# A graph recommender on one core: the sort's products over four interleaved 16-bit columns, rank picks split between three engines

## The chip, the cores and the metric

One core of a Trainium2 chip. The time is the device time of one execution in microseconds, of the slowest core, and here there is only one. Lower is better.

## What is computed

Two rounds of a weighted segment sum over 150,000 random edges of a graph with 12,501 nodes of 128 features, then 1,024 sessions of 50 items each, scored against all nodes:

```python
N = emb.shape[0]
h = emb
acc = emb
for _ in range(LAYERS):          # 2
    h = jax.ops.segment_sum(adj_val[:, None] * h[adj_col], adj_row, num_segments=N)
    acc = acc + h
graph_item_embs = acc / (LAYERS + 1)
combined = graph_item_embs[items] + item_features[items]
...
select = W_K * _l2norm(sess_emb)
scores = select @ _l2norm(graph_item_embs).T
```

All tensors are f32 or int32. The part from `combined` to `scores` (attention weights of each session, its mean, a gate, the product with all nodes) is not touched by the change.

## The kernel before

The edges come unsorted. They are read as 125 partitions of 1200 columns and sorted in five chunks (K = 5) of 240 columns by **bin**, a block of R = 256 target rows; there are NB = 49 bins. A chunk's sorted edges fill TG = 235 tiles of 128 edges; since a tile may hold edges of two bins, the table of (tile, bin) pairs has CAPS = 288 places, worked in 72 **quads** of W = 4. The place of an edge is a tile and a row in it.

**Rank.** `prep(k)` and `rank(k)` on VectorE split an edge into its fields, make one-hots over the 49 bins (L577), count with one scan over 11,760 columns (L583), and find each bin's base. The rank of an edge is its count plus the base of its bin; `pick` (L621) makes (count + base) x one-hot for each bin in f32, 49 instructions in a ring of BG = 7 buffers, and TensorE sums the 49 in PSUM with an f32 identity (L973). From the rank come the row `qf` and the tile `tf` of each edge. The sums for `tab` and `tab_s` (which bin and which gather slot a place of the table has) are made beside it.

**Permutation.** A **unit** is PW = 4 edge columns. `make_unit` on VectorE writes, for four columns at once, the one-hot of the row, `ohq` (L650, in bf16, compared with an f32 `qf` spread over 128 columns), four one-hots of the tile, `oht` (L653), and the product of `ohq` with the low part of the packed index, `ohi[.., 0:P]` (L657, factor in f32). ScalarE makes, one column at a time, the products with the index's high part (L1160) and with the three bf16 parts of the value (L1164), 16 activations a unit. In chunk 0 the high part and the first value part are made on GpSimd instead (L498). TensorE multiplies these five 128-column weights of each edge column with `oht` into two PSUM banks (L994, L997), 20 matmuls a unit. Four unit buffers stand in a ring, VectorE works AHEAD = 3 ahead, and it goes on past the last unit. `evacuate` takes the sorted indices and values out of PSUM.

**Apply.** GpSimd gathers the tiles' source rows by indirect DMA, one instruction a tile (L513), into a ring of GR = 16 groups of four tiles. A quad is eight f32 matmuls (L1034) of a gathered tile with `hot`, the one-hot of the edges' rows times their values, made by VectorE (L693) two quads ahead; VectorE adds the four products into the accumulator at the bin's place (L720), which it loads into four registers at the start of each quad. A quad waits for the group of its own number, if it is one of 59; the last 13 quads of a chunk wait for no gather. A slot is used again when the quad that can last need it is done, 12 quads after the group's own number at most. `s_add` tells TensorE that a quad's adds are done; VectorE waits for its last add before it raises it.

**Order.** Chunk 0: rank, then its 60 units alone. For each chunk k: the first hots, then prep and rank of k+1, then `merged`: three rounds of 16 quads of chunk k and 20 units of chunk k+1, then `evacuate` of k+1, then the other 24 quads of chunk k. The last chunk has quads alone. Layer 1's result goes to HBM, and layer 2 does the 360 quads of all chunks again, gathering from that result, with a small selection by VectorE in its first 50 iterations. Then follows the session part. Each engine has its instructions in this order; waits are on semaphores.

## Time and profile before

| | us |
|---|---|
| median of 3 runs | 4858.02 (4848.07 to 4860.58) |
| profiled execution | 4851.12 |
| its span, first to last instruction | 4849.4 |
| TensorE matmuls busy | 3210.6 (66%) |
| VectorE busy | 3612.7 (74%) |
| ScalarE busy | 1626.1 (34%) |
| GpSimd busy | 2926.4 (60%) |

PE is TensorE's matmul, PEld its weight load, DVE is VectorE, ACT ScalarE, POOL GpSimd, SP the engine that issues most plain DMAs. An instruction's time is from its start to its end; instructions of one engine overlap by some tens of nanoseconds, so the distance from start to start is shorter than the time of one. "issue" stands for time in which an engine waited for nothing that the profile shows. Shares of the whole span are means over stages with different limits; the stages are the rank (VectorE alone), the merged stage, quads alone, layer 2, and the session part from 4,090 us on.

### The profile page before, as it was taken

Reading aid. Unit: us, or ns where it says so; the run is one execution under the profiler, and the core shown is the slowest. Engines: PE = TensorE matmul, PEld = TensorE weight load, DVE = VectorE, ACT = ScalarE, POOL = GpSimd, SP = SyncE. Lnnn points to the kernel's source line nnn. Section 1 sums busy time; section 2 is a strip of 40 time slices with the busy share of each in tenths; the row PEclk is TensorE's granted clock in tenths of the full one; section 3 lists DMA queues with packets and bytes.
Section 4 is the critical chain, followed back from the end, with each engine's and each line's share of the span. In section 5 each row is a group of like instructions: output and inputs, shape, how many; then the busy total and the mean of one; then the engine's idle time right before and its main releaser. Section 6 shows DMA issues by size and latency. Waiting matters only on the chain.

```text
span 4849.4 us, 89364 instructions
## 1 busy us (share of the span) xinstructions
PE 3210.6 (66%) x20286; PEld 2623.2 (54%) x20287; DVE 3612.7 (74%) x10549; ACT 1626.1 (34%) x5249; POOL 2926.4 (60%) x2894
## 2 busy tenths in 40 slices
PE   3747874887488658865545565665555554577888
PEld 2536763776377547755544565555555554344444
DVE  8998988897899798876566676676766757355655
ACT  1636960993199139900000000000000002444543
POOL 2664667276537635676647757757677672774650
PEclk9989997998799879998778787887988977888989
DMA  0001111011101101123133212212122122798993
GB/s 8 0 12 30 46 44 39 14 47 45 28 24 46 47 13 35 44 69 87 46 103 82 53 41 53 52 42 52 47 52 53 47 52 71 50 84 113 132 124 137
DMA packets 150457, 262.72 MB, mean 54 GB/s; under 512 B 48559, under 2 KB 101086, under 8 KB 145086
## 3 DMA queue, kind: packets, MB, share of 16 engines
q0 software_dynamic: 88000, 180.40, 21.8%
q1 hardware_dynamic: 62206, 79.56, 4.6%
q8 instruction: 86, 1.41, 0.1%
q14 instruction: 165, 1.35, 0.1%
HBM read 195.73 MB, written 64.05 MB: 54 GB/s over the span
## 4 chain that ended last, share of the span: by engine, by line
issue 25%; DVE 18%; PE 16%; POOL 14%; ACT 14%; DMA 7%; DVEq 5%; ACTq 0%; SPq 0%; POOLq 0%
POOL arena L513 12%; ACT arena L1164 10%; PE ps_app L1034 9%; DMA scores<-arena 5%; DVE arena L720 5%; DVE arena L693 3%; ACT arena L1160 3%; DVE arena L583 3%; POOL arena L529 2%; PE ps_rank L973 2%; DVE arena L653 2%; PE ps_app L1074 2%; DVEq L712 2%; DVEq L693 1%; DMA arena<-h_rows,arena 1%
## 5 line engine op out<-in xcount | busy, mean ns | idle before, releaser
L1034 PE MATMUL ps_app<-arena 128*128 x11520 | 1721.7, 312 | 926.0 <-DVE arena L693 458.0
L1034 PEld LDWEIGHTS ps_app<-arena 128*128 128x128 f32 x11520 | 1604.6, 223 | 1037.0 <-issue 1030.7
L720 DVE TENSOR_TENSOR arena<-arena,ps_app 128x256 f32 x2880 | 1187.7, 412 | 820.9 <-PE ps_app L1034 653.3
L513 POOL DMA_INDIRECT arena<-in_emb,arena x1175 | 1264.3, 1076 | 831.3 <-PE ps_app L1034 479.8
L513 POOL DMA_INDIRECT arena<-h_rows,arena x1175 | 1116.2, 950 | 512.9 <-issue 341.6
L693 DVE TENSOR_SCALAR arena<-iota_r,arena 128x256 f32<-128x256 f32 x2928 | 1204.2, 412 | 0.6 <-DVE arena L763 0.2
L1164 ACT ACTIVATE arena<-arena 125x128 bf16<-125x128 bf16 x3360 | 1086.5, 394 | 154.9 <-DVE arena L657 154.9
L1187 ACT ACTIVATE arena<-arena 128x128 f32 x70 | 20.6, 296 | 2037.6 <-ACTq L1180 2036.2
L997 PE MATMUL ps_val<-arena 125*128 125x288 bf16 x3600 | 667.6, 296 | 0.0
L994 PE MATMUL ps_idx<-arena 125*128 125x288 bf16 x2400 | 512.9, 297 | 211.1 <-ACT arena L1164 211.1
L1160 ACT ACTIVATE arena<-arena 125x128 f16<-125x128 bf16 x960 | 378.9, 395 | 620.0 <-DVE arena L657 620.0
L529 POOL DMA_INDIRECT arena<-combined_rows,idx x400 | 387.7, 969 | 280.3 <-issue 117.3
L997 PEld LDWEIGHTS ps_val<-arena 125*128 125x128 bf16 x3600 | 363.8, 101 | 103.9
L994 PEld LDWEIGHTS ps_idx<-arena 125*128 125x128 f16 x2400 | 223.4, 101 | 317.9 <-ACT arena L1164 182.2
L653 DVE TENSOR_SCALAR arena<-iota_t,arena 125x288 bf16<-125x288 bf16 x1260 | 382.7, 365 | 0.0
L845 DVE SCALAR_TENSOR_TENSOR arena<-arena 128x128 f32<-128x128 f32 x736 | 210.4, 346 | 65.0 <-PE ps_val L1089 33.4
L1074 PE MATMUL ps_app<-arena 128*128 128x512 f32 (+1 forms) x400 | 209.9, 649 | 55.9 <-DVE arena L350 43.4
L498 POOL TENSOR_TENSOR arena<-arena 125x512 f16<-125x512 bf16 x120 | 139.0, 1177 | 152.4 <-DVE arena L657 152.4
L650 DVE TENSOR_TENSOR arena<-iota_q,arena 125x512 bf16<-125x512 bf16 x315 | 216.8, 688 | 1.6
L657 DVE TENSOR_TENSOR arena<-arena 125x512 f16<-125x512 bf16 x315 | 210.4, 668 | 0.0
L957 PE MATMUL ps_rank<-hist,ones_f 125*128 125x49 f32 x10 | 3.3, 427 | 254.6 <-DVEq L588 254.6
L1225 ACT ACTIVATE arena<-arena,gb 128x512 f32<-128x512 f32 (+1 forms) x104 | 73.4, 706 | 246.5 <-DVE arena L888 246.2
(178 smaller groups left out, 2087.4 us busy)
## 6 DMA issues: line engine op xcount, KB each, us to landing
scores<-arena SPq DMA_DIRECT2D x32, 1280.0 KB, 10.1
arena<-in_emb,arena POOLq DMA_INDIRECT x1175
arena<-h_rows,arena POOLq DMA_INDIRECT x1175
scores<-arena SPq DMA_DIRECT2D x8, 1130.5 KB, 18.8
arena<-combined_rows,idx POOLq DMA_INDIRECT x400, 11.9
h_rows<-arena SPq DMA_DIRECT2D x1, 6272.0 KB, 23.9
combined_rows<-arena SPq DMA_DIRECT2D x7, 896.0 KB, 8.6
arena<-in_emb SPq DMA_DIRECT2D x6, 896.0 KB
```

The source lines that it names most:

```text
L513: pool.indirect_dma_start(out=gath[:, at:at + D], out_offset=None, in_=table[:, :], in_offset=bass.IndirectOffsetOnAxis(ap=idx_s[:, TG0[k] ...
L529: pool.indirect_dma_start(out=seq[par][:, l, :], out_offset=None, in_=comb[:, :], in_offset=bass.IndirectOffsetOnAxis(ap=idx50[:, par, l:l ...
L650: dve.tensor_tensor(ohq[e, n], iota_q[e, :].unsqueeze(1).to_broadcast([EP, PW, P]), each(qf), ALU.is_equal).then_inc(s_q, 1)
L653: dve.tensor_scalar(oht[e, n, u, 0:cap], iota_t[e, 0:cap], tf[e, bass.ds(at0 + u, 1)], None, ALU.is_equal)
L693: return dve.tensor_scalar(hot[:, n, u, :], iota_r[:], row_s[:, at], val_s[:, at], ALU.is_equal, ALU.mult)
L720: ins = dve.tensor_tensor(part, part, ps_app[n][:, u, :], ALU.add)
L994: pe.matmul(ps_idx[:, 0:cap], ohi[0:EP, n, u, m * P:m * P + P], o, start=False, stop=False, skip_group_check=True)
L997: ins = pe.matmul(ps_val[:, 0:cap], ohv[0:EP, n, u, m * P:m * P + P], o, start=False, stop=False, skip_group_check=True)
L1034: ins = pe.matmul(ps_app[b][:, u, r * P:r * P + P], hot[:, b, u, r * P:r * P + P], gath[:, bass.ds(offs[u], D)], start=True, stop=True)
L1074: pe.matmul(ps_score[b][:, 0:w], sess_t[:, par, :], total[:, at:at + w], start=True, stop=True).then_inc(s_sc[b], 1)
L1160: act.activation(ohi[e, n, u, P:2 * P], ohq[e, n, u, :], ACT.Copy, scale=hi[e, at])
L1164: ins = act.activation(ohv[e, n, u, m * P:m * P + P], ohq[e, n, u, :], ACT.Copy, scale=v[e, at])
```

## The change

The one-hots and products of a unit are laid out with the four edge columns innermost: `[128, 4]` in place of `[4, 128]`, so that the factors of the four columns (`lo`, `hi`, `qf`, now 16 bit) are four adjacent elements that repeat over the 128 rows. The weights of one edge column are then every fourth element, for ScalarE, which reads and writes them one column at a time, and for TensorE, which loads them. VectorE makes the product with `hi` as well, in all chunks; ScalarE is left with three products a column (two in chunk 0), GpSimd with one, and both start behind the row one-hot and not behind the product with `lo`.

In the rank, VectorE multiplies the counts with the bins' one-hots in place, seven 16-bit products of 1680 columns; TensorE sums these 49 slices with a bf16 identity; the bases are picked on ScalarE (activation of the one-hot with the base as its scale, f32 out, ring of seven as before) and added by TensorE in f32. The rank is cut in two: `rank_first` (with `prep`) and `rank_rest`. Those of chunk 1 come behind chunk 0's `evacuate`; those of chunk k+2 stand ahead of and behind the last KEEP = 4 quads of chunk k, on VectorE and TensorE.

Units and hots beyond a chunk's end are no longer made. `s_add` is gone: TensorE waits on `s_acc`, and VectorE no longer waits for its last add at a quad's end. Bins are loaded eight registers at a time, for two quads, between an add and a hot of every second quad. Loops over the bins' one-hots and the last round of `merged` are written out. Five memsets at the start go; `mask` and `idx_f` move in the arena.

```diff
-        lo, hi, v1, v2, v3, qf, tf, t0, t1, pk = (view(CPAD, [CPAD], F32 if n < 7 else I32) for n in range(10))
+        v1, v2, v3, tf, t0, t1, pk = (view(CPAD, [CPAD], F32 if n < 4 else I32) for n in range(7))
+        lo, hi, qf = (view(CPAD // 2, [CPAD], dt) for dt in (F16, F16, BF16))
...
-        ohq = view(PR * PW * P // 2, [PR, PW, P], BF16)
-        ohi = view(PR * PW * 2 * P // 2, [PR, PW, 2 * P], F16)
-        ohv = view(PR * PW * 3 * P // 2, [PR, PW, 3 * P], BF16)
+        ohq = view(PR * PW * P // 2, [PR, P, PW], BF16)
+        ohi = view(PR * PW * 2 * P // 2, [PR, 2 * P, PW], F16)
+        ohv = view(PR * PW * 3 * P // 2, [PR, 3 * P, PW], BF16)
...
+            loop(eng, rounds - 1, one)
+            one(rounds - 1)
             if k + 1 < K:
                 for u in range(rounds * MIX, CHUNKS[k + 1] // PW):
                     perm_turn(k + 1, 0, u)
                 finish(k + 1)
             for q in range(rounds * TURN, QUADS[k]):
+                if q == QUADS[k] - KEEP and k + 2 < K:
+                    rank_first(k + 2)
                 apply_turn(k, 0, q)
+            if k + 2 < K:
+                rank_rest(k + 2)
...
-                pool.wait_ge(s_pd, i * PR + h + 1)
-                for dst, v in ((ohi[e, h, :, P:2 * P], hi), (ohv[e, h, :, 0:P], v1)):
-                    pool.tensor_tensor(dst, ohq[e, h], v[e, at].unsqueeze(2).to_broadcast([EP, PW, P]),
-                                       ALU.mult).then_inc(s_pp, 1)
+                pool.wait_ge(s_q, i * PR + h + 1)
+                pool.tensor_tensor(ohv[e, h, 0:P, :], ohq[e, h], v1[e, at].unsqueeze(1).to_broadcast([EP, P, PW]),
...
-            def rank(k):
+            def rank_first(k):
                 c, e = CHUNKS[k], slice(0, EP)
...
-                dve.wait_ge(s_oh, (k + 1) * NB)
+                prep(k)
+                for b in range(NB):
+                    ins = dve.tensor_scalar(oh2[:, b, :], binb[e, 0:c], iota_r[e, b:b + 1], None, ALU.is_equal)
...
+                for g in range(NB // BG):
+                    at = slice(g * BG * c, (g + 1) * BG * c)
+                    dve.tensor_tensor(seen[e, at], seen[e, at], oh[e, at], ALU.mult).then_inc(s_pick, 1)
                 dve.wait_ge(s_cum, k + 1)
...
                                            ALU.is_equal))
...
-                def pick(i):
-                    for u in range(BG):
-                        dve.wait_ge(s_pickf, k * NB + i * BG + u + 1)
-                        b = bass.ds(i * BG + u, 1)
-                        dve.scalar_tensor_tensor(out=picked[e, u, 0:c],
-                                                 in0=seen2[:, b, :].rearrange("p a c -> p (a c)"), scalar=base[e, b],
-                                                 in1=oh2[:, b, :].rearrange("p a c -> p (a c)"),
-                                                 op0=ALU.add, op1=ALU.mult).then_inc(s_pick, 1)
-                loop(dve, NB // BG, pick)
+            def rank_rest(k):
...
                 def each(v):
-                    return v[e, at].unsqueeze(2).to_broadcast([EP, PW, P])
-                dve.tensor_tensor(ohq[e, n], iota_q[e, :].unsqueeze(1).to_broadcast([EP, PW, P]), each(qf),
-                                  ALU.is_equal).then_inc(s_q, 1)
+                    return v[e, at].unsqueeze(1).to_broadcast([EP, P, PW])
+                dve.tensor_tensor(ohq[e, n], iota_q[e], each(qf), ALU.is_equal).then_inc(s_q, 1)
                 for u in range(PW):
                     dve.tensor_scalar(oht[e, n, u, 0:cap], iota_t[e, 0:cap], tf[e, bass.ds(at0 + u, 1)], None,
                                       ALU.is_equal)
                 dve.wait_ge(s_q, made)
-                dve.tensor_tensor(ohi[e, n, :, 0:P], ohq[e, n], each(lo), ALU.mult).then_inc(s_pd, 1)
+                dve.tensor_tensor(ohi[e, n, 0:P, :], ohq[e, n], each(lo), ALU.mult)
+                dve.tensor_tensor(ohi[e, n, P:2 * P, :], ohq[e, n], each(hi), ALU.mult).then_inc(s_pd, 1)
...
             def perm_turn(k, first, u):
...
+            def load_bins(t, pair):
+                dve.load(bins[pair % 2], tab[0:1, bass.ds(t, 2 * W)])
...
             def apply_turn(k, i, h):
...
-                done = mm_base[k] * W
...
+                done = mm_base[k] * W + ADDED
+                offs = [dve.snap(r, min_val=0, max_val=(NB - 1) * R)
+                        for r in bins[h // 2 % 2][n * W:n * W + W]]
+                ahead = not (isinstance(i, int) and i + h + 2 >= phases[k])
                 dve.wait_ge(s_mm, mm_base[k] + i + h + 1)
                 for u in range(W):
                     part = target(k)[:, bass.ds(offs[u], R)]
-                    dve.wait_ge(s_acc, 1 + done + i * W + h * W + u)
+                    dve.wait_ge(s_acc, done + i * W + h * W + u)
                     ins = dve.tensor_tensor(part, part, ps_app[n][:, u, :], ALU.add)
                     ins.then_inc(s_acc, 1)
-                    last = make_hot(t + 2 * W + u, n, u)
-                last.then_inc(s_hot, 1)
-                dve.wait_ge(s_acc, 1 + done + i * W + h * W + W)
-                dve.sem_inc(s_add, 1)
+                    if n and u == 1 and ahead:
+                        load_bins(t + W, h // 2 + 1)
+                    if ahead:
+                        last = make_hot(t + 2 * W + u, n, u)
+                if ahead:
+                    last.then_inc(s_hot, 1)
...
+            def rank_first(k):
...
+                dst = ps_rank[0][e, 0:c]
+                pe.matmul(dst, zero_b[:, e], iota_t[:, 0:c], start=True, stop=False, skip_group_check=True)
+                for b in range(NB):
+                    if b % BG == 0:
+                        pe.wait_ge(s_pick, k * (NB // BG) + b // BG + 1)
+                    pe.matmul(dst, ident_b[e, e], seen2[:, b, :], start=False, stop=False, skip_group_check=True)
...
+            def rank_rest(k):
...
-                def add_picks(i):
+                def add_bases(i):
                     for u in range(BG):
-                        pe.wait_ge(s_pick, k * NB + i * BG + u + 1)
+                        pe.wait_ge(s_based, k * NB + i * BG + u + 1)
...
+                loop(pe, NB // BG, add_bases)
...
                     for m in range(2):
-                        pe.matmul(ps_idx[:, 0:cap], ohi[0:EP, n, u, m * P:m * P + P], o,
+                        pe.matmul(ps_idx[:, 0:cap], ohi[0:EP, n, m * P:m * P + P, u], o,
...
-                        ins = pe.matmul(ps_val[:, 0:cap], ohv[0:EP, n, u, m * P:m * P + P], o,
+                        ins = pe.matmul(ps_val[:, 0:cap], ohv[0:EP, n, m * P:m * P + P, u], o,
...
-                pe.wait_ge(s_add, mm_base[ph] + at + i + h + 1)
+                pe.wait_ge(s_acc, ADDED + (mm_base[ph] + at + i + h - 1) * W)
...
+            def rank(k):
+                c, e = CHUNKS[k], slice(0, EP)
+                oh2 = oh[e, 0:NB * c].rearrange("p (b c) -> p b c", c=c)
+                act.wait_ge(s_base, k + 1)
+                def pick_bases(i):
+                    for u in range(BG):
+                        act.wait_ge(s_pickf, k * NB + i * BG + u + 1)
+                        b = bass.ds(i * BG + u, 1)
+                        act.activation(picked[e, u, 0:c], oh2[:, b, :].rearrange("p a c -> p (a c)"), ACT.Copy,
+                                       scale=base[e, b]).then_inc(s_based, 1)
+                loop(act, NB // BG, pick_bases)
...
                 n, e = h, slice(0, EP)
-                act.wait_ge(s_pd, made_base[k] + i * PR + h + 1)
+                act.wait_ge(s_q, unit_base[k] + i * PR + h + 1)
...
-                    if k:
-                        act.activation(ohi[e, n, u, P:2 * P], ohq[e, n, u, :], ACT.Copy, scale=hi[e, at])
                     for m, v in enumerate((v1, v2, v3)):
                         if k == 0 and m == 0:
                             continue
-                        ins = act.activation(ohv[e, n, u, m * P:m * P + P], ohq[e, n, u, :], ACT.Copy,
+                        ins = act.activation(ohv[e, n, m * P:m * P + P, u], ohq[e, n, :, u], ACT.Copy,
```

## Rows read from the trace of the kernel before

**Rows 1.** Windows: stretch, us, busy (count) PE, PEld, DVE, ACT, POOL, clock, DMA.

```profile
98.00:320.00 222.00, 160.24 (x1206) 114.26 (x1207) 221.25 (x378) 145.70 (x477) 137.95 (x120) 0.98 0.00 0
...
779.00:857.00 78.00, 27.62 (x128) 24.07 (x128) 71.47 (x152) 0.00 (x0) 46.90 (x25) 0.63 0.10 26
...
857.00:1147.00 290.00, 250.37 (x1958) 206.90 (x1959) 261.23 (x769) 280.46 (x960) 147.01 (x144) 0.95 0.13 34
...
2590.00:4090.00 1500.00, 892.83 (x5437) 822.89 (x5435) 1008.78 (x3442) 0.38 (x3) 1034.10 (x1089) 0.82 0.19 49
```

**Rows 2.** Timeline, chunk 0's permutation: start, us, engine, line, operation, count.

```profile
204.58 0.68 DVE L650 TENSOR_TENSOR arena<-iota_q,arena 125x512 bf16<-125x512 bf16 x1
...
204.83 2.32 POOL L498 TENSOR_TENSOR arena<-arena 125x512 f16<-125x512 bf16 x2 [1.27 <-DVE arena L657]
...
205.18 2.47 DVE L653 TENSOR_SCALAR arena<-iota_t,arena 125x288 bf16<-125x288 bf16 x4
...
208.18 0.68 DVE L650 TENSOR_TENSOR arena<-iota_q,arena 125x512 bf16<-125x512 bf16 x1
```

**Rows 3.** Timeline, merged stage of chunk 1.

```profile
1012.92 0.69 DVE L650 TENSOR_TENSOR arena<-iota_q,arena 125x512 bf16<-125x512 bf16 x1
...
1013.53 0.96 DVE L653 TENSOR_SCALAR arena<-iota_t,arena 125x288 bf16<-125x288 bf16 x4
...
1013.68 0.41 PE L994 MATMUL ps_idx<-arena 125*128 125x288 bf16 x2
...
1014.29 0.41 PE L994 MATMUL ps_idx<-arena 125*128 125x288 bf16 x2
...
1014.40 0.62 DVE L657 TENSOR_TENSOR arena<-arena 125x512 f16<-125x512 bf16 x1
...
1014.95 0.41 DVE L720 TENSOR_TENSOR arena<-arena,ps_app 128x256 f32 x1
...
1017.58 0.69 DVE L650 TENSOR_TENSOR arena<-iota_q,arena 125x512 bf16<-125x512 bf16 x1
```

**Rows 4.** Timeline, chunk 1 and layer 2; brackets: idle time, releaser.

```profile
856.71 0.69 DVE L650 TENSOR_TENSOR arena<-iota_q,arena 125x512 bf16<-125x512 bf16 x1
...
931.67 1.95 PE L1034 MATMUL ps_app<-arena 128*128 x16
...
933.90 0.94 POOL L513 DMA_INDIRECT arena<-in_emb,arena  x1 [100.69 <-PE ps_app L1034]
...
1188.38 2.05 PE L1034 MATMUL ps_app<-arena 128*128 x16 [0.33 <-issue]
...
2883.01 0.94 POOL L513 DMA_INDIRECT arena<-h_rows,arena  x1 [26.63 <-PE ps_app L1034]
...
3821.97 1.07 POOL L513 DMA_INDIRECT arena<-h_rows,arena  x1 [14.36 <-PE ps_app L1034]
```

**Rows 5.** Timeline, VectorE in the last quads of chunk 0.

```profile
763.10 0.42 DVE L720 TENSOR_TENSOR arena<-arena,ps_app 128x256 f32 x1 [0.52 <-issue]
...
766.32 0.42 DVE L720 TENSOR_TENSOR arena<-arena,ps_app 128x256 f32 x1 [0.52 <-issue]
```

**Rows 6.** Costliest groups of the page: busy us, mean ns, idle before.

```profile
L513 POOL DMA_INDIRECT arena<-h_rows,arena x1175 | 1116.2, 950 | 512.9 <-issue 341.6
...
L997 PEld LDWEIGHTS ps_val<-arena 125*128 125x128 bf16 x3600 | 363.8, 101 | 103.9
```

**Rows 7.** Groups by line, shapes apart: VectorE's small steps.

```profile
L621 DVE SCALAR_TENSOR_TENSOR arena<-arena,base 125x240 f32 x245 | 98.0, 463 | 10.5 <-PE ps_rank L973 5.6 <-DVE arena L613 2.4 <-issue 0.7
...
L568 DVE TENSOR_TENSOR arena<-arena 125x240 f32<-125x240 f32 x5 | 2.0, 402 | 0.0
...
L585 DVE CAST upto<-arena 125x49 f32<-125x49 f16 x5 | 1.0, 204 | 0.2
...
L601 DVE CAST tiles_i<-tiles_inc 128x49 int32<-128x49 f32 x5 | 0.9, 190 | 0.2
```

**Rows 8.** Groups by line, 952 to 1148 us: gathers.

```profile
L513 POOL DMA_INDIRECT arena<-in_emb,arena x131 | 134.1, 1024 | 58.8 <-issue 37.5 <-PE ps_app L1034 21.3
```

More of the change, by code:

```diff
@@ L61 @@
 MIX = 20
+KEEP = 4
 GROUPS = [-(-t // W) for t in TG]
@@ L94, in sem @@
             return ctx.enter_context(nc.semaphore(name))
-        WORDS = 47456
+        WORDS = 46176
         arena = sb("arena", [P, WORDS], F32)
@@ L392, in one @@
                             perm_turn(k + 1, i * MIX, u)
-            loop(eng, rounds, one)
+            loop(eng, rounds - 1, one)
+            one(rounds - 1)
             if k + 1 < K:
@@ L694, in make_hot @@
                                          ALU.is_equal, ALU.mult)
+            bins = [[dve.alloc_register(f"bin_{h}_{u}") for u in range(2 * W)] for h in range(2)]
+            def load_bins(t, pair):
+                dve.load(bins[pair % 2], tab[0:1, bass.ds(t, 2 * W)])
             def start_apply(k):
                 first = TILE0[k] if k < K else 0
-                wait(dve, s_hot, hot_base[k])
+                load_bins(first, 0)
+                wait(dve, s_hot, mm_base[k])
                 for n in range(2):
@@ L702, in start_apply @@
                     ins.then_inc(s_hot, 1)
-            regs = [[dve.alloc_register(f"bin_{h}_{u}") for u in range(W)] for h in range(2)]
             def apply_turn(k, i, h):
@@ L741, in _ @@
                 if k + 1 < K:
-                    prep(k + 1)
-                    rank(k + 1)
                     start_perm(k + 1)
@@ L775, in _ @@
             loop(dve, L, lambda i: [select(i), [apply_turn(K, i * RING, h) for h in range(RING)]])
-            loop(dve, phases[K] // RING, lambda i: [apply_turn(K, i * RING, h) for h in range(RING)], L)
+            loop(dve, phases[K] // RING - 1, lambda i: [apply_turn(K, i * RING, h) for h in range(RING)], L)
+            for h in range(RING):
+                apply_turn(K, phases[K] - RING, h)
             dve.wait_ge(s_sel, 1 + ST * L)
-            dve.wait_ge(s_hot, hot_base[K + 1])
+            dve.wait_ge(s_hot, mm_base[K + 1])
+            dve.wait_ge(s_acc, ADDED + mm_base[K + 1] * W)
             dve.sem_inc(s_l2, 1)
@@ L1036, in apply_quad @@
                 ins.then_inc(s_mm, 1)
-            rank(0)
+            rank_first(0)
+            rank_rest(0)
             open_banks(0)
@@ L1174, in _ @@
             for k in range(K):
+                rank(k)
                 loop(act, CHUNKS[k] // PTURN, lambda i: [perm_turn(k, i, h) for h in range(PR)])
```

84 lines of the change are left out of this document (44 added, 40 removed).

## The prediction, made before the changed kernel was run

> **What bounds the kernel now.** I read the windows view by stage first, then the timeline inside each stage, then the releasers of the slow steps. The span, 4849.4 us, falls into five kinds of stretch, each with its own limit.
>
> Chunk 0's permutation alone, 98 to 320 us: VectorE is busy 221 of 222 us [rows 1]. The timeline shows why: the four bf16 one-hots over tiles (L653) take 2.47 us, where they take 0.96 later, because they stand still while GpSimd's two products (L498, 2.32 us) run; a unit of four edge columns comes every 3.60 us [rows 2, 3].
>
> The rank stage between chunks, 779 to 857: VectorE 71 of 78 us, ScalarE nothing [rows 1].
>
> The merged stage, 857 to 1147: ScalarE is busy 280.46 of 290 us with 960 activations, 0.292 us each [rows 1]; at 16 per unit that is 4.67 us a unit, and four quads go with five units, so a round of 4 quads and 5 units takes 23.4 us. VectorE's own work is less: a unit 2.03 us (1012.92 to 1014.95), a quad 2.63 (to 1017.58) [rows 3], 20.7 a round. TensorE's: 0.61 us per edge column, 2.44 a unit [rows 3], 1.95 a quad [rows 4], 20.0 a round.
>
> After the merged stage, quads run alone. While they need gathers they go at GpSimd's pace, and the last 13 quads of a chunk, which need none, at VectorE's: 3.22 us from one first add to the next, of which 0.52 is an "issue" gap ahead of it [rows 5] in which VectorE loads its four bin registers.
>
> Layer 2, 2590 to 4090: GpSimd. Its 1175 gathers take 0.95 us and leave 0.29 us of "issue" each [rows 6], 1.24 us at best, 1458 us in all. It waits long only where it has run ahead: the slot of group g comes free at quad g+12, so at a chunk's end it gathers 16 groups and stands until quad 12 of the next (26.63 us at the first of four such borders, 14.36 at the last, [rows 4]).
>
> **The change part by part.** Durations are those of the profiled execution (4851.1 us, span 4849.4); the median of the runs shown, 4858.0, is 6.9 above it.
>
> *Merged stage, four times.* ScalarE loses the fourth product per column (hi): 12 activations, 3.50 us a unit, 17.5 a round. VectorE gains it: three two-source products of 512 columns in place of two, all operands now 16 bit. No two-source operation on 16-bit operands alone is in the trace, so I bound it. Upper end: 0.61 us from start to start, as L650 with its f32 operand [rows 3]. The column's price is (0.69 - 0.402)/272 = 1.06 ns (L650 [rows 3] against the 240-column L568 [rows 7]); if two columns go at a time, 0.27 us comes off: 0.34. I take 0.36, near the lower end, because the nearest one-source row on 16 bit, L653, does 288 columns in 0.22 us (four in 0.87, [rows 3]), under 288 x 1.06 ns = 0.31, so this engine does pass 16-bit columns faster; the 0.02 is for the short rows of four. A unit is then 3 x 0.36 + 0.87 = 1.95 us, a round 4 x 2.7 + 5 x 1.95 = 20.6. The Trainium skill, "VectorE: DVE Perf Modes", section on the perf-mode tier table, gives two-source operations on bf16 in SBUF two results a cycle; no run here shows that yet, and an estimate from that page, 256 cycles for 512 columns, would also give about 0.35.
>
> So ScalarE falls from 23.4 to 17.5, and VectorE and TensorE are next at 20 to 21. But GpSimd is as near: a gather in this stage takes 1.024 us plus 0.29 [rows 8, 6], 16 of them 21.0 us a round. It cannot start group 16 before quad 12 is done. Before: first unit at 856.7, quad 12 done at 933.6 (+76.9), quad 58 at 1190.4 (+333.7) [rows 4]. After: quad 12 at about +69 (three rounds of 20.9 and 6 us of filling); then 43 groups x 4 x 1.315 = 226 us, landing and the product 5: quad 58 at +300. **34 us a chunk, 136 in four.** Bounds: 20 (rounds at 22.5, gathers drawn out) to 45 (gathers at 1.24 us throughout).
>
> *Chunk 0.* GpSimd keeps one product of two and starts it on the place one-hot. Unit: 0.36 + 0.87 + one GpSimd product of 2.32/2 = 1.16 in which the one-hots stand + 2 x 0.36 = 3.1, against 3.60 [rows 2], and 0.1 less as the GpSimd product partly overlaps the first one-hots: 3.02. TensorE (2.44) and ScalarE (8 x 0.292 = 2.34) lie under that. **60 x 0.58 = 35 us.** Bounds: nothing, to 54 (2.7 a unit, half the product hidden).
>
> *Rank.* Removed: 49 two-operation picks, 98.0 us in five chunks, 19.6 each [rows 7]. Added: seven products of 1680 columns, 0.9 us each at two columns a time, 6.5 (12 at one), and 49 bf16 matmuls behind them under VectorE's remaining steps. The bases go through ScalarE (49 activations of 240 columns: not in the trace; 0.292, as at 128 columns, to 0.55, in proportion; I take 0.40, near TensorE's own pace) and 49 f32 adds. For chunks 2 to 4, all of this moves ahead of the last four quads; ScalarE fills its seven buffers under them, but TensorE adds the bases only behind quad 71, some 17 us of which VectorE's last quad covers 3. From quad 68's first add (766.3, [rows 5]) to the first unit (856.7, [rows 4]) it was 90.4 us: -19.6 + 6.5 + 14 + 2.5 (VectorE waits for quad 68's product, queued on TensorE behind the rank) - 6 (loop gaps, quad gaps, eight one-hots no longer made past the end) = 88. The move thus buys about 2; between -8 and +10. For chunks 0 and 1 there are no quads to cover, and it is even. Nine more quads (59 to 67) are faster by 0.32, 3 us. That is 5 us for each of chunks 0 to 2, whose last quads carry a rank: **15 us**, and 1 at the start for five memsets fewer.
>
> *Quads alone.* The register load (eight, every second quad) moves between an add and a one-hot, and the wait for the last add at a quad's end goes. The gap of 0.52 goes to between 0 and 0.52 a quad (0.52 if eight registers cost twice four); I take 0.20, a load half hidden by the add: 0.32 saved. Where GpSimd paces, that buys nothing, and what is late next is the gather. At a chunk border of layer 2, quads 59 to 71 and 0 to 12 (26 quads) stand between GpSimd and its next slot: 26 x 0.32 = 8.3 us, under the waits of 14 to 27. Four borders 33, the final 13 quads 4 and the one-hots past the end 1. Layer 1's last chunk has one border (10) and one tail (5). **54 us**; bounds 8 to 90.
>
> Sum: 136 + 35 + 16 + 54 = 241; span 4608, run 4610, **median 4617 us**.
>
> **The rivals.**
>
> *The strided reads slow ScalarE (chance 0.13).* Its operands now lie 8 bytes apart. At 0.39 us an activation, 12 take what 16 took, and the merged stages win nothing; chunk 0 wins 25: with the 16 and the 54, 95 us in all, **4763**. Against it: VectorE's cast L585 reads every 240th f16 and takes 0.204 us, as its neighbours on dense columns (L601, 0.190) [rows 7]; ScalarE has no such row. The Trainium skill, "Vector Engine (DVE) Microarchitecture Reference", section "Measured stream behaviour on trn2", has streams of that engine that hop at every element at 1.7 to 2.0 ns a column in place of 1.05; carried over to this engine, that rule would be this rival. "SBUF — State Buffer", on cachelines, asks for two hits in 16 bytes, which 8 bytes just give, and speaks for the forecast. No row here decides.
>
> *The strided weights bound TensorE: slower (0.08).* All 6000 permutation weight loads now take every fourth column. At 0.101 us [rows 6] they lie under matmuls of 0.12. If one takes L, a unit takes 20 L, a round 7.8 + 100 L. The gains are used up at L = 0.173: twelve rounds in four chunks cost 48 x (17.3 + 7.8 - 23.4) = 82, against chunk 0's 8, the 16 and the 54. At twice the present price (0.202) a round is 28.0, +221 us, chunk 0 +26, less 70: **5035**. For it: no weight load in the trace has a step; against it, L585 again.
>
> *The products stay at one column a time (0.09).* A VectorE unit is 0.87 + 3 x 0.60 = 2.67, a round 24.2: +9 us a chunk, the rank +5.5 five times, chunk 0 +8, against 70 from the rest: **4858**, no change.
>
> **How the numbers follow.** The forecast has 0.70. Its own range is 4530 to 4710, from the bounds above taken together (not all at one end). Up to ScalarE's rival the range reaches 4775; left out are the two others and a little, 0.2. **Range 4525 to 4775.** A measurement can tell 0.3%, 15 us. Faster: 0.70 + 0.13 + a part of the third rival, 0.85; same 0.05; slower 0.10.
>
> **What would show it.** Right: the 512-column products near 0.45 us busy (0.36 apart); weight loads near 0.10; ScalarE still 0.29 an activation and no longer the releaser in the merged stage; GpSimd without idle time from quad 12 to 58; 2.9 us from quad to quad at a chunk's end; waits of GpSimd at layer 2's borders shorter by 8. Wrong: weight loads over 0.17; ScalarE busy through the merged stage; a rank that takes over 100 us from quad 68 to the first unit, as TensorE and ScalarE pass each base to and fro.

## The result, and the profile after

The changed kernel takes 4547.8 us (median of 4 runs, 4540.2 to 4556.0) against 4857.2: ratio 0.9366, 95% interval 0.9345 to 0.9387. Forecast were 4617 us, a range of 4525 to 4775, and faster. The gain of 309 us is larger than the 241 of the forecast. From span to span (4849.4 to 4547.6) it falls into these stretches, taken between VectorE's first adds of quads and its first instructions of units:

| stretch | before | after | gained | forecast |
|---|---|---|---|---|
| start to the first unit | 94.6 | 91.7 | 2.9 | 1 |
| chunk 0, first to 60th unit | 210.7 | 154.0 | 56.7 | 35 |
| rank of chunk 1; quad 58 to first unit, three times | 94.1; 122.6 | 88.7; 114.3 | 30.3 | 15 |
| first unit to quad 58, four times | 333.9 | 300.2 | 135.0 | 136 |
| quads alone in layer 1, layer 2, the rest | 2746.6 | 2669.8 | 76.8 | 54 |

Windows of the changed kernel (stretch, us, then busy time and count of PE, PEld, DVE, ACT, POOL, clock, DMA), answering to [rows 1]: chunk 0's units, the merged stage of chunk 1, and layer 2.

```profile
95.00:245.00 150.00, 149.96 (x1150) 129.63 (x1151) 150.00 (x403) 150.00 (x461) 65.31 (x58) 0.99 0.00 0
750.00:1053.00 303.00, 273.51 (x2157) 254.56 (x2156) 270.31 (x894) 228.86 (x720) 182.78 (x176) 0.95 0.15 39
2250.00:3780.00 1530.00, 926.65 (x5713) 852.91 (x5714) 1070.02 (x3641) 0.00 (x0) 1109.38 (x1164) 0.82 0.21 54
```

In the merged stage ScalarE, 97% busy before, stands at 76%; TensorE and VectorE are at 90%, and GpSimd, whose issue time of 0.30 a gather doesn't count as busy, hardly waits (below). In chunk 0 TensorE, VectorE and ScalarE are all busy throughout.

The timeline of the changed kernel. First chunk 0 (answers to [rows 2]), then the merged stage of chunk 1 ([rows 3, 4]):

```profile
94.28 0.42 DVE L649 TENSOR_TENSOR arena<-iota_q,arena 125x512 bf16<-125x512 bf16 x1
94.62 1.68 DVE L651 TENSOR_SCALAR arena<-iota_t,arena 125x288 bf16<-125x288 bf16 x4
94.88 1.13 POOL L504 TENSOR_TENSOR arena<-arena 125x512 bf16<-125x512 bf16 x1 [1.48 <-DVE arena L649]
96.89 0.41 DVE L649 TENSOR_TENSOR arena<-iota_q,arena 125x512 bf16<-125x512 bf16 x1
...
750.07 0.43 DVE L649 TENSOR_TENSOR arena<-iota_q,arena 125x512 bf16<-125x512 bf16 x1
...
815.11 1.07 POOL L519 DMA_INDIRECT arena<-in_emb,arena  x1 [79.25 <-PE ps_app L1058]
818.18 0.41 DVE L726 TENSOR_TENSOR arena<-arena,ps_app 128x256 f32 x1
...
855.46 3.96 ACT L1201 ACTIVATE arena<-arena 125x128 bf16<-125x128 bf16 x12 [0.47 <-DVE arena L649]
...
866.31 0.42 DVE L649 TENSOR_TENSOR arena<-iota_q,arena 125x512 bf16<-125x512 bf16 x1
866.65 0.96 DVE L651 TENSOR_SCALAR arena<-iota_t,arena 125x288 bf16<-125x288 bf16 x4
...
868.14 0.41 DVE L726 TENSOR_TENSOR arena<-arena,ps_app 128x256 f32 x1
...
1052.84 0.42 DVE L726 TENSOR_TENSOR arena<-arena,ps_app 128x256 f32 x1 [0.35 <-PE ps_app L1058]
```

A unit takes 1.83 us of VectorE (866.31 to 868.14) where one product fewer took 2.03; an operation of 512 columns is 0.34 from start to start (866.31 to 866.65). By VectorE's first adds, quad 12 comes 68.1 us behind the first unit and quad 58 302.8 behind it; GpSimd sets out again at 65.0 (815.11), as soon as quad 12's product is done.

Groups by line of the whole span (busy, mean ns, idle before), answering to [rows 6]:

```profile
L519 POOL DMA_INDIRECT arena<-h_rows,arena x1175 | 1120.1, 953 | 450.4 <-issue 346.4 <-DMA h_rows<-arena 65.9 <-PE ps_app L1058 38.1
L1021 PEld LDWEIGHTS ps_val<-arena 125*128 125x128 bf16 x3600 | 416.6, 116 | 33.6
```

A weight load with a step takes 0.116 us (0.101 dense), still under a matmul. Layer 2's gathers are as they were; GpSimd's waits at the four borders went from 26.6, 25.8, 14.6 and 14.4 (the first and last in [rows 4]) to 12.4, 14.5, nothing and nothing, as the timeline has them (the third row is the place of the third border):

```profile
2624.39 0.94 POOL L519 DMA_INDIRECT arena<-h_rows,arena  x1 [12.39 <-PE ps_app L1058]
...
2934.40 0.95 POOL L519 DMA_INDIRECT arena<-h_rows,arena  x1 [14.52 <-PE ps_app L1058]
...
3193.65 0.94 POOL L519 DMA_INDIRECT arena<-h_rows,arena  x1 [0.30 <-issue]
```

The last quads of layer 1, by the first add of each (answers to [rows 5]: 3.22), and the rank of chunk 2:

```profile
703.13 6.70 DVE L596 TENSOR_TENSOR arena<-arena 125x1680 f16<-125x1680 f16 x7
...
745.12 0.41 DVE L636 CAST arena<-ps_rank 125x240 int32<-125x240 f32 x1 [16.00 <-PE ps_rank L999]
...
2190.99 0.42 DVE L726 TENSOR_TENSOR arena<-arena,ps_app 128x256 f32 x1
...
2193.61 0.42 DVE L726 TENSOR_TENSOR arena<-arena,ps_app 128x256 f32 x1
...
2196.47 0.42 DVE L726 TENSOR_TENSOR arena<-arena,ps_app 128x256 f32 x1
```

2.62 and 2.86 us in turn: the quad that holds the load of eight registers is the longer by 0.24. The seven rank products take 0.96 each, and VectorE then stands 16.00 us until TensorE has added the last base.

### The profile page after: what moved, and what is told of

The parts are those of the page before. It is cut to its first block, busy times and chain, and to the rows that moved or that the text cites. A ratio compares the mean times of both kernels' runs of the same rounds, so it can differ in the third digit from the quotient of the medians.

```text
span 4547.6 us, 84478 instructions
## 1 busy us (share of the span) xinstructions
PE 3202.9 (70%) x20531; PEld 2744.1 (60%) x20532; DVE 3392.0 (75%) x10502; ACT 1531.2 (34%) x4534; POOL 2882.5 (63%) x2829
## 4 chain that ended last, share of the span: by engine, by line
DVE 27%; PE 23%; issue 20%; POOL 17%; DMA 7%; DVEq 6%; ACT 0%; SPq 0%; ACTq 0%; POOLq 0%
POOL arena L519 14%; PE ps_app L1058 11%; DVE arena L726 9%; DMA scores<-arena 5%; DVE arena L694 5%; POOL arena L535 3%; PE ps_val L1021 3%; DVE arena L586 3%; DVE arena L651 2%; PE ps_rank L996 2%; PE ps_idx L1018 2%; DVEq L694 2%; PE ps_app L1100 2%; DVE arena L656 2%; DVEq L700 2%
## 5 line engine op out<-in xcount | busy, mean ns | idle before, releaser
L1058 PEld LDWEIGHTS ps_app<-arena 128*128 128x128 f32 x11520 | 1603.0, 222 | 994.0 <-issue 991.9
L519 POOL DMA_INDIRECT arena<-in_emb,arena x1175 | 1286.2, 1095 | 636.5 <-issue 347.9
L1021 PE MATMUL ps_val<-arena 125*128 125x288 bf16 x3600 | 642.2, 287 | 0.0
L1018 PE MATMUL ps_idx<-arena 125*128 125x288 bf16 x2400 | 496.7, 288 | 27.5 <-ACT arena L1201 26.4
L1021 PEld LDWEIGHTS ps_val<-arena 125*128 125x128 bf16 x3600 | 416.6, 116 | 33.6
L651 DVE TENSOR_SCALAR arena<-iota_t,arena 125x288 bf16<-125x288 bf16 x1200 | 327.9, 339 | 0.0
L1018 PEld LDWEIGHTS ps_idx<-arena 125*128 125x128 f16 x2400 | 266.4, 116 | 69.5 <-issue 32.3
L1188 ACT ACTIVATE arena<-arena,base 125x240 f32 x245 | 100.4, 491 | 533.8 <-DVEq L605 501.3
L504 POOL TENSOR_TENSOR arena<-arena 125x512 bf16<-125x512 bf16 x60 | 67.6, 1127 | 159.9 <-DVE arena L649 159.9
L355 DVE TENSOR_SCALAR arena<-ps_app,rsc 128x512 f32<-128x512 f32 (+1 forms) x100 | 73.3, 733 | 103.6 <-SPq L473 74.7
L1100 PEld LDWEIGHTS ps_app<-arena 128*128 128x128 f32 x400 | 74.2, 208 | 119.3 <-DVE arena L355 49.9
```

Of the source, the lines that this page charges most:

```text
L519: pool.indirect_dma_start(out=gath[:, at:at + D], out_offset=None, in_=table[:, :], in_offset=bass.IndirectOffsetOnAxis(ap=idx_s[:, TG0[k] ...
L651: dve.tensor_scalar(oht[e, n, u, 0:cap], iota_t[e, 0:cap], tf[e, bass.ds(at0 + u, 1)], None, ALU.is_equal)
L1018: pe.matmul(ps_idx[:, 0:cap], ohi[0:EP, n, m * P:m * P + P, u], o, start=False, stop=False, skip_group_check=True)
L1021: ins = pe.matmul(ps_val[:, 0:cap], ohv[0:EP, n, m * P:m * P + P, u], o, start=False, stop=False, skip_group_check=True)
L1058: ins = pe.matmul(ps_app[b][:, u, r * P:r * P + P], hot[:, b, u, r * P:r * P + P], gath[:, bass.ds(offs[u], D)], start=True, stop=True)
L1100: pe.matmul(ps_score[b][:, 0:w], sess_t[:, par, :], total[:, at:at + w], start=True, stop=True).then_inc(s_sc[b], 1)
```

## The experiments

Each is the changed kernel with the edit shown. The chips differ: beside these runs the kernel before took 4825 to 4837 us, beside the last 4857, and the session part, which no edit touches, took 735 to 752 us (from the last quad's first add) in place of 766. So stretches are compared, and whole times only for the last run. A second measurement of the changed kernel, to stand beside that run, gave no result.

**The product with hi back on ScalarE.**

```diff
+                if k == 0:
+                    ins = dve.tensor_tensor(ohi[e, n, P:2 * P, :], ohq[e, n], each(hi), ALU.mult)
...
+                    if k:
+                        act.activation(ohi[e, n, P:2 * P, u], ohq[e, n, :, u], ACT.Copy, scale=r1[e, at])
```

(`r1` is refilled with the high part in f32 for this.)

> The changed kernel, with the product with hi back on ScalarE in chunks 1 to 4 (interleaved layout kept). In the changed kernel ScalarE's product takes 0.329 us (12 in 3.95) where it took 0.292 with dense operands, and yet the merged stage gained what was forecast. Theory 1, ScalarE's share was what mattered and its strided operands do cost 0.037 each: 16 products make 5.26 us a unit, 26.3 a round of 4 quads and 5 units, slower than the kernel before (23.4); first unit to quad 58 goes from 300 us to about 369 a chunk, in four chunks +276, some 4820 us. Theory 2, ScalarE's 0.329 hides a start-up that overlaps, and it can go at 0.292: 334 us a chunk, +136, some 4685. Theory 3, the 16-bit products on VectorE alone made the gain, and ScalarE was only the engine seen last: within 20 us of 4548.

Measured 4713 us; first unit to quad 58 takes 344.3 in the mean, between theories 1 (369) and 2 (334). Its window and ScalarE's timeline:

```profile
860.00:1040.00 180.00, 152.82 (x1204) 138.39 (x1203) 138.43 (x464) 180.00 (x593) 111.81 (x112) 0.97 0.16 41
```

```profile
950.91 0.56 ACT L1202 ACTIVATE arena<-arena 125x128 f16<-125x128 bf16 x1
...
952.13 0.56 ACT L1202 ACTIVATE arena<-arena 125x128 f16<-125x128 bf16 x1
```

Four products come every 1.22 us, 0.305 each. The 0.329 of the expectation was wrong: 12 in 3.95 hold the run-out of the last, which takes 0.56. ScalarE's round is 16 x 5 x 0.305 = 24.4, a little worse than the 23.4 before, and the stage is slower than before by 10 us a chunk. So taking hi off ScalarE was needed; its strided operands cost some 4% (0.305 for 0.292).

**16-bit factors without the interleaving, and interleaving without 16-bit factors.**

```diff
-        ohq = view(PR * PW * P // 2, [PR, P, PW], BF16)
+        ohq = view(PR * PW * P // 2, [PR, PW, P], BF16)
...
-                    return v[e, at].unsqueeze(1).to_broadcast([EP, P, PW])
+                    return v[e, at].unsqueeze(2).to_broadcast([EP, PW, P])
```

> The changed kernel with the interleaved layout undone (four edge columns outermost, as before) but with 16-bit factors. Theory 1, the products pass two columns at a time because every operand is 16 bit, whatever its step: VectorE's 512-column products stay at 0.41 us, ScalarE falls back to 0.292 a product and 17.5 us a round, and the time stays at 4548 within 15 us. Theory 2, the factor's adjacent elements are what lets two columns pass, and a factor that stands still over 128 columns drops it: the three products take about 0.6 us apart, a unit 0.87 + 1.83 = 2.7 us, a round 10.5 + 13.5 = 24.0 against 20.6, in twelve rounds and four chunks +164; chunk 0's unit 1.6 + 1.8 = 3.4 against 2.61, +48; some 4760 us.

```diff
-        v1, v2, v3, tf, t0, t1, pk = (view(CPAD, [CPAD], F32 if n < 4 else I32) for n in range(7))
-        lo, hi, qf = (view(CPAD // 2, [CPAD], dt) for dt in (F16, F16, BF16))
+        v1, v2, v3, tf, lo, hi, qf, t0, t1, pk = (view(CPAD, [CPAD], F32 if n < 7 else I32) for n in range(10))
```

> The changed kernel with lo, hi and qf in f32 again, in the interleaved layout: each product has one f32 operand of four elements. Theory 1, one f32 operand takes the pace of the whole product back to a column at a time: 0.61 us apart as in the kernel before, a round of 24 us, chunk 0 +48, some 4760 us. Theory 2, the interleaving is what counts and the factor's type doesn't: 0.34 us apart and 4548 within 15 us.

Measured 4743 and 4739 us: chunk 0's units +47 in both, first unit to quad 58 343 to 344 in both. The timeline of the first:

```profile
951.40 0.69 DVE L655 TENSOR_TENSOR arena<-arena 125x512 f16<-125x512 bf16 x1
952.00 0.69 DVE L656 TENSOR_TENSOR arena<-arena 125x512 f16<-125x512 bf16 x1
...
956.55 3.62 ACT L1201 ACTIVATE arena<-arena 125x128 bf16<-125x128 bf16 x12 [2.13 <-DVE arena L649]
```

With either half of the edit missing an operation takes 0.60 from start to start in place of 0.34, and it is VectorE for which ScalarE waits. Both halves are needed, and the merged stage is then slower than in the kernel before by 10 us a chunk, as the third rival had it (9). The Trainium skill, "VectorE: DVE Perf Modes", section "Mode 2×_1P", asks for a 16-bit type and a step of one; a factor that stands still over 128 columns has no step of one, and the trace agrees.

**Who bounds the merged stage now.**

```diff
-                    for m in range(2):
+                    for m in range(1):
...
-                    for m in range(3):
+                    for m in range(2):
```

> The changed kernel without the product with hi and without the third value part, on VectorE, ScalarE and TensorE (the sorted indices then lack their high bits and the values their third part): in a round TensorE loses 4.9 of 20.2 us, VectorE 1.7 of 20.0, ScalarE a third of 19.7; GpSimd's gathers stay as they are. Theory 1, from quad 12 to quad 58 GpSimd's gathers set the pace: this stretch keeps its 234.6 us (chunk 1, first adds at 818.2 and 1052.8); only chunk 0 (-20) and the first three rounds (-7 a chunk) get shorter: about 4500 us. Theory 2, TensorE (97% busy) sets it and GpSimd only waits in step: 46 quads at 18.3 / 4 us, 210, or less; with chunk 0 and the start about 4400 us.

4448.4 us. Quad 12 to quad 58 takes 224.5 in the mean of four chunks against 231.5. Groups by line in chunk 1, from where GpSimd has set out again to just ahead of quad 58, first of the changed kernel (816.2 to 1047 us), then of this one (775.9 to 1001):

```profile
L519 POOL DMA_INDIRECT arena<-in_emb,arena x170 | 177.9, 1046 | 53.6 <-issue 49.4 <-PE ps_app L1058 4.2
```

```profile
L519 POOL DMA_INDIRECT arena<-in_emb,arena x172 | 173.2, 1007 | 52.4 <-issue 51.5 <-PE ps_app L1057 0.9
```

GpSimd waits for others 4.2 of 231 us. With a quarter of TensorE's work gone, the stretch shrinks by 7.0, of which the gathers' own gain makes some 6: in the mean of four chunks one takes 0.999 us in place of 1.035, and there are 172. Theory 1: GpSimd bounds it.

**Chunk 0's value product on VectorE.**

```diff
+                if k == 0:
+                    ins = dve.tensor_tensor(ohv[e, n, 0:P, :], ohq[e, n], each(v1b), ALU.mult)
...
-            loop(pool, CHUNKS[0] // PTURN, lambda i: [perm_turn(i, h) for h in range(PR)])
```

> The changed kernel with chunk 0's first value product on VectorE (16 bit) and not on GpSimd. In the changed kernel a unit of chunk 0 takes 2.61 us: VectorE's four tile one-hots take 1.68 there beside GpSimd's product (1.13), and 0.96 in the merged stage. Theory 1, that standing still is what sets 2.61: VectorE falls to 4 x 0.34 + 0.87 = 2.23 and TensorE (20 matmuls, 0.61 to 0.62 per column) is next at 2.48, ScalarE at 2.46 (8 at 0.308): 60 units of 0.13, 8 us less. Theory 2, ScalarE is as late as VectorE, since its eight products and the last one's run-out of 0.56 fill the unit (busy through it in the changed kernel): 2.6 as now, no gain. The other stages are not touched.

4513.6 us. The stretch takes 143.5 for 154.0; a unit 2.47, and it is TensorE for which VectorE now waits:

```profile
150.84 0.43 DVE L650 TENSOR_TENSOR arena<-iota_q,arena 125x512 bf16<-125x512 bf16 x1 [0.19 <-PE ps_val L1023]
...
153.31 0.43 DVE L650 TENSOR_TENSOR arena<-iota_q,arena 125x512 bf16<-125x512 bf16 x1 [0.21 <-PE ps_val L1023]
```

Theory 1 in kind; the gain is 10.5 where 8 were expected. Up to the next chunk's first unit 2.9 of the 10.5 go back, as VectorE is further ahead of TensorE when it ends.

**Quads: loads and the wait.**

```diff
+                load_bins(t, n)
...
-                    if n and u == 1 and ahead:
-                        load_bins(t + W, h // 2 + 1)
```

> The changed kernel with the bins loaded four registers at a time at the start of every quad, as before (no wait for the last add). At a chunk's end the changed kernel needs 2.61 and 2.87 us from quad to quad in turn, 2.74 in the mean, the kernel before 3.22. Theory 1, the register loads made most of that: a load of four costs about what one of eight does (0.26 to 0.40), so a quad takes 2.61 + 0.35 = 2.96, and of the 0.48 a half comes back: layer 2's four borders (26 quads each) +23, other quads alone +15, some 4585 us. Theory 2, the wait for the last add was the cost, and the loads lie under the adds either way: 2.74 stays, 4548 within 10 us.

```diff
+                dve.wait_ge(s_acc, done + i * W + h * W + W)
+                dve.sem_inc(s_add, 1)
...
-                pe.wait_ge(s_acc, ADDED + (mm_base[ph] + at + i + h - 1) * W)
+                pe.wait_ge(s_add, mm_base[ph] + at + i + h + 1)
```

> The changed kernel with VectorE's wait for its last add at the end of each quad and the semaphore it then raises, for which TensorE waits (bins still eight at a time). Theory 1, the loads made the gain: the last add has had a hot behind it when the wait comes, so a quad takes 0.05 to 0.1 more than 2.74, some 4560 us. Theory 2, the wait made it: the engine stands until the last add and hot are out, 0.3 or more a quad, 3.0 to 3.1 from quad to quad, some 4590 us or more. If neither alone explains the 0.48, loads and wait share it.

4523.4 and 4567.1 us. First adds of successive quads at the end of layer 1, of the one with four registers and of the one with the wait:

```profile
2168.57 0.42 DVE L725 TENSOR_TENSOR arena<-arena,ps_app 128x256 f32 x1
...
2171.19 0.42 DVE L725 TENSOR_TENSOR arena<-arena,ps_app 128x256 f32 x1
```

```profile
2206.16 0.42 DVE L727 TENSOR_TENSOR arena<-arena,ps_app 128x256 f32 x1
...
2209.01 0.42 DVE L727 TENSOR_TENSOR arena<-arena,ps_app 128x256 f32 x1
```

| us a quad | layer 1's end (quads 60 to 70) | layer 2's last border (quad 60 to 12) |
|---|---|---|
| before: wait, loads of four | 3.25 | 3.51 |
| wait, loads of eight | 3.00 | 3.23 |
| no wait, loads of four | 2.63 | 3.07 |
| no wait, loads of eight (the change) | 2.77 | 2.92 |

Neither theory fits alone, for the two don't add. The trace shows the load, an instruction of VectorE's sequencer. Six loads of four registers at layer 1's end in the kernel before (shortest, median and longest in ns):

```profile
L712 DVEq TENSOR_LOAD <-tab x6: 341/342/344, 2431.5 to 2447.8; - x6
```

With the wait, the load of four starts 0.54 us behind the start of the quad's last add and stands in the open. Without it, in the run with four registers, it starts 0.05 ahead of that add and lies under adds and one-hots. The load of eight takes 0.60 in the changed kernel and puts off the one-hot behind it by 0.25. At layer 1's end the wait's removal is worth 0.62 with loads of four, and pairing the loads then costs 0.14. In the loops of layer 2 pairing gains 0.15.

**The rank in one piece.**

```diff
-                if q == QUADS[k] - KEEP and k + 2 < K:
-                    rank_first(k + 2)
                 apply_turn(k, 0, q)
             if k + 2 < K:
+                rank_first(k + 2)
                 rank_rest(k + 2)
```

> The changed kernel with the rank in one piece behind the last quad of a chunk (as before in place, but with the new work split of the three engines). Theory 1, as forecast: the four quads cover only the first seven of 49 bases, since the rest can be added only behind quad 71; VectorE waits 17.8 us for them in the changed kernel and would wait about 20 here: +2 to +3 us for each of chunks 0 to 2, some 4555 us. Theory 2, the four quads (11 us of VectorE) cover as much of the bases: +9 to +11 a chunk, some 4580 us.

4512.9 us. Quad 58 to the first unit: 115.5, 113.8, 115.4, against 115.5, 113.6, 113.7: 0.6 in the mean, less than the chunks differ among themselves, and under the 2 to 3 of theory 1; theory 2, with 9 to 11, is out. VectorE's wait for the bases, in the rank of chunk 2, is longer by 3.2:

```profile
739.58 0.41 DVE L635 CAST arena<-ps_rank 125x240 int32<-125x240 f32 x1 [19.17 <-PE ps_rank L998]
```

But the changed kernel pays as much elsewhere. There quad 68's product stands on TensorE behind the rank, and VectorE waits for it:

```profile
717.29 0.42 DVE L726 TENSOR_TENSOR arena<-arena,ps_app 128x256 f32 x1 [3.28 <-PE ps_app L1058]
```

**Seven bases behind each of seven quads.**

```diff
-KEEP = 4
+KEEP = 7
...
                 apply_turn(k, 0, q)
+                if q >= QUADS[k] - KEEP and k + 2 < K and add_bases is not None:
+                    add_bases(k + 2, q - QUADS[k] + KEEP)
```

> The changed kernel with the first part of the rank ahead of the last seven quads of a chunk (four before), and TensorE adding seven of the 49 bases behind each of these quads, where it added all of them behind the last. Theory 1, as the split kernel's waits say (VectorE stands 17.8 us for the bases, ScalarE makes one in about 0.41 and TensorE adds one in 0.22): seven bases go beside a quad at 2.9 us for ScalarE and 1.95 + 7 x 0.22 = 3.5 for TensorE, so seven quads take 24.5 and the wait is gone: 24.5 in place of 7 x 2.74 + 17.8 = 37.0, 12 us for each of chunks 0 to 2: q58 to first unit about 102 for 114. Theory 2, TensorE and ScalarE pass the seven buffers to and fro, and each quad waits behind a ring: 2.9 + 1.95 a quad, 34 us, 3 a chunk at most. Theory 3, the early bases take TensorE from quads that VectorE waits for, and nothing is won.

4500.9 us. Quad 58 to the first unit 109.0 for 114.3, 5.3 a chunk. The timeline shows why not 12 (its first two rows are gathers under the rank, for the last section):

```profile
1074.74 24.64 POOL L521 DMA_INDIRECT arena<-in_emb,arena  x1 [0.30 <-issue]
...
1103.61 1.58 POOL L521 DMA_INDIRECT arena<-in_emb,arena  x1 [0.30 <-issue]
...
1111.81 3.01 PE L997 MATMUL ps_rank<-arena,ident 125*125 125x240 f32 x14
1112.11 0.42 DVE L728 TENSOR_TENSOR arena<-arena,ps_app 128x256 f32 x1 [1.67 <-PE ps_app L1064]
...
1116.74 0.42 DVE L728 TENSOR_TENSOR arena<-arena,ps_app 128x256 f32 x1 [1.69 <-PE ps_app L1064]
```

An f32 addition is two rows of matmul, 0.43 us, not 0.22: seven and a quad make 4.63, and TensorE is what VectorE waits for. No theory as written; TensorE's load is the price that was too low.

**Tile one-hots in one two-source operation.**

```diff
-                for u in range(PW):
-                    dve.tensor_scalar(oht[e, n, u, 0:cap], iota_t[e, 0:cap], tf[e, bass.ds(at0 + u, 1)], None,
-                                      ALU.is_equal)
+                dve.tensor_tensor(oht[e, n, 0:cap, :], iota_t4[e, 0:cap, :],
+                                  tf[e, at].unsqueeze(1).to_broadcast([EP, cap, PW]), ALU.is_equal)
```

> The changed kernel with the four tile one-hots of a unit (four one-source operations of 288 columns) made by one two-source operation of 1152 columns, all 16 bit, the four columns interleaved as in the other products; TensorE then reads its moving operand at every fourth element. In the changed kernel's merged stage a gather of GpSimd that overlaps a tile one-hot takes 1.15 us (49 of them), the others 1.00 (120); in layer 2, beside f32 work of VectorE alone, 0.95. Theory 1, the one-source 16-bit one-hots hold GpSimd up: without them the gathers take 0.96 to 1.0, and quad 12 to quad 58 takes some 222 us in place of 231 (43 groups of 4 gathers, 0.05 each), VectorE's unit 0.34 + 0.63 + 0.68 = 1.65. Theory 2, any 16-bit operation of VectorE holds them: gathers stay at 1.04 and the stretch at 231. Theory 3, TensorE pays for the steps of the moving operand (0.12 us a matmul now): at 0.24 the round goes from 20.2 to 32 us and the time rises by more than 500 us.

5249 us: theory 3. The merged stage from 699 us on:

```profile
700.11 0.75 DVE L651 TENSOR_TENSOR arena<-iota_t,arena 125x1152 bf16<-125x1152 bf16 x1
...
700.46 1.90 POOL L520 DMA_INDIRECT arena<-in_emb,arena  x1 [0.30 <-issue]
...
703.73 0.95 PE L1022 MATMUL ps_val<-arena 125*128 125x288 bf16 x3
```

Three matmuls in 0.95 us against 0.53, an edge column (two and three) in 1.27 against 0.62: a step in the moving operand doubles a matmul, where the same step in the weights adds 15 ns to a load that is hidden. What theory 1 expected of the gathers doesn't come either: those that meet the new operation take 1.83 us (49 of them between 600 and 900 us), the others 0.95 (94). What the four one-source one-hots alone do to a gather, this run doesn't show.

**Bases spread behind fourteen quads, the rank ahead of the last 20.**

```diff
-KEEP = 4
+KEEP = 20
+BESIDE = [4, 4, 4, 4, 4, 4, 4, 3, 3, 3, 3, 3, 3, 3]
...
+                n = q - QUADS[k] + KEEP
+                if 0 <= n < len(BESIDE) and k + 2 < K and add_bases is not None:
+                    add_bases(k + 2, sum(BESIDE[:n]), sum(BESIDE[:n + 1]))
```

> The changed kernel with three edits that the runs so far point to: chunk 0's first value product on VectorE (7 us net in its own run); the first part of the rank ahead of the last 20 quads of a chunk (four before), which puts it among the quads that go at GpSimd's pace; and TensorE's 49 base additions spread behind the next 14 quads, four behind each of seven and three behind each of seven. An addition takes TensorE 0.43 us (seven in 3.0), a quad 1.95. Theory 1: the quads 52 to 58 wait for gathers (4 to 6 us a quad), so four additions (1.7) lie under that; behind quads 59 to 65 three (1.3) make 3.25 against VectorE's 2.74, 3.5 in all; the 17.8 us for which VectorE stands go, 14 a chunk; and GpSimd gathers up to four groups (21 us) under the rank, of which up to 10 a chunk come back as quads that need not wait. In three chunks 42 to 72, with chunk 0 50 to 80 us less than the changed kernel: ratio to it 0.982 to 0.989. Theory 2: a gather that starts under the scan of 11,760 columns takes 24.6 us, GpSimd is late for quads 52 to 58 by that, and what the bases win is lost: within 10 us of the changed kernel but for chunk 0's 7.

4471.1 us (median of 5, 4467.6 to 4479.0): 0.9205 of the kernel before, interval 0.9191 to 0.9219, 77 us less than the changed kernel by their medians. Quad 12 to the next first unit goes from 345.9 to 320.8 in the mean, 25 for each of three chunks; chunk 0 gives 10.8 and takes 2.9 back. The timeline:

```profile
1038.59 0.94 POOL L523 DMA_INDIRECT arena<-in_emb,arena  x1 [41.86 <-PE ps_app L1065]
...
1041.87 0.42 DVE L734 TENSOR_TENSOR arena<-arena,ps_app 128x256 f32 x1 [0.71 <-PE ps_app L1065]
...
1045.28 0.42 DVE L734 TENSOR_TENSOR arena<-arena,ps_app 128x256 f32 x1 [0.47 <-PE ps_app L1065]
...
1101.14 0.39 DVE L641 CAST arena<-ps_rank 125x240 int32<-125x240 f32 x1
```

GpSimd has gathered what it may and stands 41.86 us under the rank; then quads come every 3.41 us, at TensorE's pace and not the gathers', and at the end VectorE waits for no base at all. Theory 1, a little above its upper end (72 for the three chunks, measured 75). What the spread bases and the earlier rank give each was not taken apart. The run beats both kernels.

## Why the prediction was right, and where it missed

The merged stage was forecast at 34 us a chunk and quad 58 at +300; measured are 33.8 in the mean and 300.2. The mechanism is the one forecast: products at 0.34 (0.36), ScalarE no longer the releaser, GpSimd next. That the sum fits so closely is in part luck, for two misses cancel. GpSimd sets out at +65.1 in the mean of four chunks, not +69, and from there to quad 58's product it takes 234.9 us and not 231, as a gather takes 1.34 with its issue, not 1.315. ScalarE's round was put at 17.5 and is 12 x 5 x 0.305 = 18.3.

Chunk 0 was mis-sized: 3.02 us a unit against 2.61. The step that failed is "one GpSimd product of 1.16 in which the one-hots stand": the four took 1.68, 0.72 above their 0.96, so part of GpSimd's 1.13 passes beside them; that and the cheaper products make 57 us of 35. The run without that product shows what moving it to VectorE still gives: 0.14 a unit, until TensorE is next.

The quads were mis-sized at "I take 0.20, a load half hidden by the add". The forecast priced the loads alone; the two runs and the loads in their traces show that the wait for the last add had kept them in the open. And the step of 0.32 came from the unrolled quads at 3.22, while layer 2's loops stood at 3.51 and won 0.59. At the borders 11 to 15 us came back, not 8, and at two of them GpSimd's wait is gone, which caps the gain: there the gathers are next, as forecast.

The rank came out right in its direction alone. Moving it ahead of the last four quads buys 0.6 (forecast 2), and in chunks 2 to 4 VectorE waits 16.0 us for bases, where 14 were forecast. Its stretches gained 30 and not 15. The step that failed is "there are no quads to cover, and it is even", of chunks 0 and 1: from chunk 0's last unit to chunk 1's first, 5.4 us were gained. VectorE in the rank of chunk 1, first before, then after:

```profile
330.46 1.75 DVE L577 TENSOR_SCALAR arena<-arena,iota_r 125x240 bf16 x7 [0.47 <-DVE arena L568]
...
343.96 24.66 DVE L583 TENSOR_TENSOR_SCAN arena<-ones_f,arena 125x11760 f16<-125x11760 f32 x1
...
397.68 0.41 DVE L637 CAST arena<-ps_rank 125x240 int32<-125x240 f32 x1 [0.31 <-PE ps_rank L976]
```

```profile
261.23 9.96 DVE L582 TENSOR_SCALAR arena<-arena,iota_r 125x240 bf16<-125x240 bf16 x49
...
271.23 24.66 DVE L586 TENSOR_TENSOR_SCAN arena<-ones_f,arena 125x11760 f16<-125x11760 f32 x1
...
329.02 0.41 DVE L636 CAST arena<-ps_rank 125x240 int32<-125x240 f32 x1 [19.16 <-PE ps_rank L999]
```

The 49 one-hots, written out, take 10.0 in place of 13.5 up to the scan. `evacuate` starts 6.4 us behind chunk 0's last unit in place of 11.5, as three units past the end are no longer made. But from the scan's start to the rank it is 57.8 in place of 53.7: here the picks on three engines cost 4.1 us, as VectorE stands 19.16 for the last of them. The runs that spread the bases take that wait away in chunks 2 to 4. In the later stretches quads 58 to 67 have 4.1 in chunk 0 (29.4 to 25.2) where 3 were forecast; the rest of them was not taken apart.

Of the rivals, strided reads on ScalarE cost 4%, not a third; strided weight loads stay hidden; the products do pass two columns at a time. The second rival names the right danger in the wrong operand: strided moving data would have made the kernel slower.

## What to carry to other kernels

Two-source products on VectorE went from 0.60 to 0.34 us only when every operand was 16 bit and stepped by one, so interleave the broadcast factor; let the stepped side be the weights or ScalarE's operand, not TensorE's moving one. A wait at the end of a loop body costs more than its own length where it keeps register loads from running ahead. A step split over three engines gains nothing while one of them still waits for the last of it in the open. Put work that needs no gathers ahead of quads that wait for gathers, and spread an engine's small steps over iterations in which it has slack.

## What was not expected of the hardware

A gather on GpSimd grows beside VectorE's operations with two operands in SBUF: 1.83 us against 0.95 with the 1152-column one, 24.64 beside the scan of 11,760 columns and 1.58 beside the 1680-column products. f32 one-hots and adds from PSUM leave it at 0.95, and the rank's one-source bf16 one-hots of 240 columns at 0.97 (7 gathers in the run with bases behind seven quads). The Trainium skill, "SBUF — State Buffer", section "Who interferes with whom", has them contend with a GpSimd instruction that reads SBUF, but infers that they take only the read side and leave descriptor generation alone. A gather takes its row numbers from SBUF, and these rows show it held up, so for gathers the inference doesn't hold; the measurement decides. The same page, section "Specifications (TRN2)", asks for two hits in a 16-byte line, which bf16 at a step of four just gives; weight loads (0.116) and ScalarE (0.305) agree nearly, the moving operand (twice the time) does not.
